# Batching the four weighing products of an attention tile, and a separate issue order for every iteration

### What does this kernel compute?

```python
x = x + L0_attn(ln(x))          # A1: 16 heads of 8, causal softmax attention, LoRA weights
x = x + L0_xattn(ln(x), ctx)    # A2: causal linear attention, features elu(.)+1, normalised by cumsum of q features
x = x + L0_ffn(ln(x))           # F3: 8 experts of width 256, silu-gated, top 2
x = x + L1_attn(ln(x))          # L4: 16 heads of 64, linear attention, gated
x = x + L1_xattn(ln(x), ctx)    # A5: 16 heads of 8, softmax attention over ctx, with a mask
x = x + L1_ffn(ln(x))           # F6: 8 experts of width 512, relu, top 1
```

### What does the change do?

The weighing products move to one step at the end of the attention on TensorE. The steps in which they stood stay as empty steps. In the linear attention the wait ahead of the product `z_out` is now explicit. The six strings for each engine become eighteen, one for each iteration, the first and the last among them.

```diff
@@ run
-            front, turn_1, turn_2, back = FRONT[engine], TURN_1[engine], TURN_2[engine], BACK[engine]
-            in_turn("", A1(e, a1, 0))
+            order = iter(ORDER[engine])
+            in_turn(next(order), A1(e, a1, 0))
...
             for u in range(B - 2):
-                in_turn(front, A1(e, a1, u + 2), A2(e, a2, u + 1), F3(e, f3, u))
+                in_turn(next(order), A1(e, a1, u + 2), A2(e, a2, u + 1), F3(e, f3, u))
...
             for u in range(B - 2):
-                in_turn(back, L4(e, l4, u + 2), A5(e, a5, u + 1), F6(e, f6, u, f6_banks))
+                in_turn(next(order), L4(e, l4, u + 2), A5(e, a5, u + 1), F6(e, f6, u, f6_banks))
@@ pe_attention, softmax
                 for i in range(NI - 1):
-                    weigh(i)
                     yield
@@ pe_attention, linear
                     last.then_inc(s["st_out"], 1)
                     yield
                     if i == 2:
-                        e.wait_ge(s["p_ready"], NI * (n - 1) + 2)
-                        weigh(0)
                         yield
-                for i in (1, 2):
-                    weigh(i)
-                    yield
+                yield
+                yield
                 e.wait_ge(s["qrow_ready"], n)
+                e.wait_ge(s["p_ready"], NI * (n - 1) + 3)
                 e.matmul(PS[:, b0, 0:D], s["mask_t"], s["qrow"][:], start=True, stop=True).then_inc(s["z_out"], 1)
                 yield
-            weigh(NI - 1)
+            if not s["soft"]:
+                e.wait_ge(s["p_ready"], NI * (n - 1) + 2)
+            for i in range(NI):
+                weigh(i)
             yield
```

The strings of TensorE for a front iteration and for a back iteration, before, and those of the first front and the second back iteration after:

```diff
 front, 0 = A1, 1 = A2, 2 = F3
-"20201002112100002202002000202112210011211211021012012"
+"20200102111200020202002022001110201210201112120121011202"
 back, 0 = L4, 1 = A5, 2 = F6
-"1121021020202211202102002012202201020012101101120011212101"
+"1121102020202212001202120201200022012212021011111100210101021"
```

More of the change, by code:

```diff
@@ L48 @@
 }
[L51 to L85, removed]
+ORDER = {
+    "pool": [
+        "00",
+        "0011",
+        "202011",
+        "201201",
+        "220101",
+        "201201",
+        "201120",
+        "202011",
+        "220101",
+        "120210",
+        "112200",
+        "120021",
+        "122001",
+        "112200",
+        "122001",
+        "112200",
+        "1100",
+        "00",
+    ],
+    "dve": [
+        "0000000000000000000",
+        "00111011111110001000101110100001111011000",
+        "220102102222222222122222202000022101210000202210112122111222112221120021211220212210",
+        "220012102221222222222222002200012102020002022101112122111222111212202202111222102210",
+        "220102022212222122222222220000021022010010202210121211211222111122201220211220212201",
+        "220102120122222222222222220000022101120000202201112122111222122121120210211222102201",
+        "220101202222222222221220022020012202010001202210122112111222112122101022211222012210",
+        "220012022222222122222120020202012202000011202210121212111222112211202120211202201221",
+        "22002012212222222221222202022021211100222001021221110121220111202201100220020000100000112222020",
+        "11201220012212121212020202202120222202200221111210202122200222220200000022000002011222101022",
+        "112201200222212111102002102210021010220010002010002200010022000112201210",
+        "112120200122212201122102020000212102110021000122010200000000002121201012",
+        "112210200222211200220111220100201022211200210001100200000000002112201012",
+        "110221200121222210112202020102001220111021020020010022000000000211220011",
+        "111202020121222210221012200011010022201110002220100200000020020011201210",
+        "112012020222222112100101202011202001210001120002102000020000001212201102",
+        "110101111101100000100100001011111001101110",
+        "00000000000000000000000",
+    ],
+    "act": [
+        "0000000000",
+        "0101111010011000010",
+        "202201012111221002020021002121",
+        "201202021112112002200021201102",
+        "202120021112112000202021021021",
+        "210222001121121000202021210021",
+        "202012021121121002020021220101",
+        "202021021211121000220021202011",
+        "20221200111210102002000200211021020",
+        "121010022020020021120002011210112002",
+        "12101200202000002000112111000112",
+        "12101202002000200021100111001120",
+        "12102010202002000002101110112100",
+        "12101202200020000011011201200101",
+        "12102012000020002021010121010011",
+        "12012120020000002001011121201100",
+        "11010011001000100",
+        "0000000",
+    ],
+    "pe": [
+        "000000000000000000000",
+        "00101011010001100001111100011110001000",
+        "20200102111200020202002022001110201210201112120121011202",
+        "20210001221100022002020002201010112211021012121021012201",
+        "22021000112100020202020022101112020111002102120121001221",
+        "22102000112100002202020002211010021201121021121210102012",
+        "20200012111200002202020000220111220101201112120121001221",
+        "20200012111200020202020002211120012010120121120101212012",
+        "2202010111202020202002200111121021011212010210210020021",
+        "11211020001120102001202100022122112012001121120120120012201",
+        "1121102200012021212202120002000202120022110111111212201200011",
+        "1121102020202212001202120201200022012212021011111100210101021",
+        "1121102020202021220122122002020010221001201111111020121000112",
+        "1121102020202211220120202102022000102211211111102100200101120",
+        "1121102020202212011200212020200012202212210011111100210101210",
+        "1121021202020201220121200020100202102121201111110021021201102",
+        "11101000111010011001100110000001011010110",
+        "00000000000000000000",
+    ],
@@ L278, in run @@
             all_banks = f6_banks + [l4["bank"], l4["bank"] + 1]
-            front, turn_1, turn_2, back = FRONT[engine], TURN_1[engine], TURN_2[engine], BACK[engine]
-            in_turn("", A1(e, a1, 0))
+            order = iter(ORDER[engine])
+            in_turn(next(order), A1(e, a1, 0))
             if second:
                 second()
-            in_turn(START[engine], A1(e, a1, 1), A2(e, a2, 0))
+            in_turn(next(order), A1(e, a1, 1), A2(e, a2, 0))
             if later:
@@ L286, in run @@
             for u in range(B - 2):
-                in_turn(front, A1(e, a1, u + 2), A2(e, a2, u + 1), F3(e, f3, u))
-            in_turn(turn_1, L4(e, l4, 0), A2(e, a2, B - 1), F3(e, f3, B - 2))
-            in_turn(turn_2, L4(e, l4, 1), A5(e, a5, 0), F3(e, f3, B - 1))
+                in_turn(next(order), A1(e, a1, u + 2), A2(e, a2, u + 1), F3(e, f3, u))
+            in_turn(next(order), L4(e, l4, 0), A2(e, a2, B - 1), F3(e, f3, B - 2))
+            in_turn(next(order), L4(e, l4, 1), A5(e, a5, 0), F3(e, f3, B - 1))
             for u in range(B - 2):
-                in_turn(back, L4(e, l4, u + 2), A5(e, a5, u + 1), F6(e, f6, u, f6_banks))
-            in_turn(END[engine], A5(e, a5, B - 1), F6(e, f6, B - 2, all_banks))
-            in_turn("", F6(e, f6, B - 1, all_banks))
+                in_turn(next(order), L4(e, l4, u + 2), A5(e, a5, u + 1), F6(e, f6, u, f6_banks))
+            in_turn(next(order), A5(e, a5, B - 1), F6(e, f6, B - 2, all_banks))
+            in_turn(next(order), F6(e, f6, B - 1, all_banks))
         @block.sync
```

### Where does the old version spend its time?

One profiled execution on the slowest core, in us unless ns is written; L12 is line 12 of the kernel. 1 busy time (PEld: TensorE's weight loads), 2 busy tenths in 40 slices (PEclk: granted clock), 3 DMA queues, 4 the chain that ended last, 5 costly groups with the idle time before them and its releaser, 6 DMA issues.

```text
span 700.7 us, 12531 instructions
## 1 busy us (share of the span) xinstructions
PE 602.0 (86%) x4906; PEld 494.9 (71%) x4936; DVE 459.9 (66%) x1381; ACT 247.1 (35%) x690; POOL 54.1 (8%) x155
## 2 busy tenths in 40 slices
PE   4677788888898898889898998989989899898977
PEld 3354667677686777777767787777877777777766
DVE  1345587878787787879676757737567475773543
ACT  1131242414243433334343433434334443342411
POOL 3010101010100101010101001010010100101000
PEclk9565598989989898999999999999999999998989
DMA  9910000000000000000000000000000000000000
GB/s 343 432 63 1 1 1 2 1 1 0 2 1 1 1 1 1 1 2 1 1 1 1 1 2 4 1 6 0 2 5 1 5 1 5 1 1 5 1 5 5
DMA packets 2715, 16.00 MB, mean 23 GB/s; under 512 B 312, under 2 KB 1472, under 8 KB 2272
## 3 DMA queue, kind: packets, MB, share of 16 engines
q1 hardware_dynamic: 2656, 15.19, 5.4%
HBM read 14.67 MB, written 0.52 MB: 22 GB/s over the span
## 4 chain that ended last, share of the span: by engine, by line
PE 76%; DVE 12%; ACT 5%; issue 4%; POOL 2%; DMA 1%; POOLq 0%; SPq 0%; DVEq 0%; ACTq 0%
PE PS L1019 9%; PE PS L928 9%; PE PS L1026 7%; PE PS L967 5%; PE PS L812 5%; PE PS L818 4%; PE PS L831 4%; PE PS L868 3%; PE PS L934 3%; PE PS L848 3%; DVE a_mx L400 2%; PE PS L863 2%; PE PS L1000 2%; PE PS L904 2%; PE PS L843 2%
## 5 line engine op out<-in xcount | busy, mean ns | idle before, releaser
L928 PE MATMUL PS<-f_xT,in_w 128*128 128x128 f32 x512 | 79.0, 302 | 5.0 <-DVE in_x L526 4.6
L1019 PEld LDWEIGHTS PS<-f_xT,in_w 128*128 128x128 f32 x512 | 67.6, 203 | 14.9 <-issue 5.5
L928 PEld LDWEIGHTS PS<-f_xT,in_w 128*128 128x128 f32 x512 | 69.5, 210 | 12.0 <-DVE in_x L526 9.4
L1019 PE MATMUL PS<-f_xT,in_w 128*128 128x128 f32 x512 | 75.4, 295 | 2.2 <-DVE in_x L649 1.8
L1026 PE MATMUL PS<-in_w,f_work 128*128 128x128 f32 x512 | 69.0, 278 | 0.8 <-DVE f_work L638 0.8
L1026 PEld LDWEIGHTS PS<-in_w,f_work 128*128 128x128 f32 x512 | 63.0, 192 | 9.0 <-issue 7.3
L701 ACT ACTIVATE a_qk<-PS,in_w 128x128 f32<-128x128 f32 x192 | 53.3, 379 | 19.4 <-PE PS L812 14.1
L708 ACT ACTIVATE a_p<-PS 128x512 f32<-128x512 f32 x64 | 37.8, 598 | 62.1 <-PE PS L868 62.1
L638 DVE TENSOR_SCALAR f_work<-PS,in_w 128x128 f32<-128x128 f32 x128 | 36.0, 344 | 29.7 <-PE PS L1019 29.7
L736 ACT ACTIVATE f_work<-PS 128x256 f32<-128x256 f32 x64 | 24.4, 381 | 75.1 <-PE PS L928 74.9
L967 PE MATMUL PS<-in_w,l_xT 128*128 128x512 f32 x96 | 49.0, 608 | 0.0
(11 more groups left out here) (166 smaller groups left out, 1078.6 us busy)
## 6 DMA issues: line engine op xcount, KB each, us to landing
in_w<-in_w_dram SPq DMA_DIRECT2D x1, 4124.0 KB, 33.7
in_w<-in_w_dram SPq DMA_DIRECT2D x1, 3076.0 KB, 16.4
in_w<-in_w_dram SPq DMA_DIRECT2D x1, 3072.0 KB, 22.5
in_w<-in_w_dram SPq DMA_DIRECT2D x2, 772.0 KB, 15.3
in_w<-in_w_dram SPq DMA_DIRECT2D x1, 900.0 KB, 9.6
in_x<-in_x_dram SPq DMA_DIRECT2D x1, 512.0 KB, 5.6
in_ctx<-in_ctx_dram SPq DMA_DIRECT2D x1, 512.0 KB, 7.9
out_dram<-in_x SPq DMA_DIRECT2D x8, 64.0 KB, 1.6
```

The costliest lines, as they stand in the source:

```text
L928: last = e.matmul(PS[:, b0 + x % 2, at:at + T], w[:, x, c, :], s["xT"][:], start=True, stop=True)
L1019: last = e.matmul(PS[:, bank, c * 128:c * 128 + T], s["w"]["w1"][:, x, c, :], s["xT"][:], start=True, stop=True)
```

### How fast was the old version?

| what | value |
|---|---|
| time, median of 3 runs (lowest to highest) | 700.19 us (698.63 to 700.35) |
| the profiled execution: time, span | 702.54 us, 700.7 us |
| granted TensorE clock, mean | 0.91 |
| PE, matmuls | 602.0 us busy (86%), x4906 |
| DVE | 459.9 us (66%), x1381 |
| ACT | 247.1 us (35%), x690 |
| POOL | 54.1 us (8%), x155 |
| chain that ended last, by engine | PE 76%; DVE 12%; ACT 5%; issue 4%; POOL 2%; DMA 1% |
| weighing products, line 831, matmul | 35.4 us in 768 records, mean 298 ns |

### Faster or slower?

The edit cost 1.4% of the run time.

The changed kernel takes 710.41 us (median of 5 runs, 705.62 to 711.12) against 699.89 us before (median of 5, 697.59 to 700.35). The ratio is 1.0137, 95% interval 1.0104 to 1.0169: slower by about 10 us, where 692 us was forecast and 703 us was the upper end of the range. The profiled execution took 705.62 us (span 703.8 us); it is the fastest of the five, so the trace shows the loss smaller than the median does.

A forecast was written before the change was run, and what follows sets the result against it. The prediction took TensorE to bound both long stretches, with VectorE close behind in the front. Its sum was 700 - 6 (front and turning) - 2 (back) + 2 (stall) - 2 (orders) = 692 us, range 682 to 703 us.

The forecast's parts named there:

- TensorE bounds the long stretches, and batching saves interruptions: Front and back iterations: TensorE busy 213 of 250 and 250 of 270 us; entering a weighing group costs 0.13 us, leaving 0.19.
- 0.8 us for each front iteration, 6 us with the turning ones: Six front and two turning iterations: 0.4 us from fewer weighing groups plus 0.4 us from fewer narrow blocks, in each.
- 2 us for one group instead of two: Six back iterations: going from two weighing groups to one saves 0.3 us each, or 2 us together.
- a stall of 0.3 to 0.6 us an iteration: Back iterations: four weighings behind the last scores wait for ScalarE's last two exponentials, 0.3 to 0.6 us each, cancelling 2 us.
- The new orders are worth a gain of 2 us: Orders per iteration may shorten or lengthen TensorE's idle time, 37 us front and 20 us back; 2 us of gain allowed.
- The other side, 705 us: Every iteration's batched weighings wait about 1 us, new orders delay VectorE in front: 705 us; chance of slower 0.19.
- the 8 us of gain: Whole kernel: the forecast gain from 700 to 692 us, which the case for 705 us said would be undone.

### Why the prediction missed

**The main cause.** The changed kernel took 710.41 us against 699.89 us. The second iteration, in which only two streams run, A1 (the softmax attention) on tile 1 and A2 (the linear attention) on tile 0, got new orders that make one attention wait for the other. With those four strings alone in the kernel before, it took 713.64 us against 700.81 us; with them alone put back in the changed kernel, it took 694.86 us, ratio 0.993 to before. In the traces, the stretch from the preceding output product to the iteration's last residual is 36.64 us before and 49.25 us after. A1 is a chain of about a dozen hand-offs between TensorE, VectorE and ScalarE, and each engine takes its instructions in the written order. In the changed kernel ScalarE copies A1's k at 52.59 us, behind A2's q, k and two exponentials, and VectorE splits it at 56.95 us, behind A2's first features; TensorE waits 6.86 us. Then TensorE has A2's first scores between A1's and waits 2.36 us more. The stretch cut at five points shows where the time went (us; the last column is the changed kernel with A1's copy, split and scores let through):

| from one point to the next | before | changed | strings put back | A1 let through |
|---|---|---|---|---|
| output product of tile 0 to the first product of A1 tile 1 | 3.18 | 4.65 | 3.19 | 4.66 |
| to its first scores | 8.46 | 15.27 | 8.12 | 8.94 |
| to the product of its negated maxima | 4.31 | 9.09 | 4.31 | 5.60 |
| to its last score step | 5.50 | 5.69 | 5.69 | 5.69 |
| to the last residual | 15.19 | 14.55 | 12.91 | 15.91 |

The 12.6 us are lost ahead of the last score step: 1.5 us because VectorE normalises A1's tile behind A2's, 6.8 us by the late copy and split, and 4.8 us with A2's scores and features among A1's, a part of it at a lower clock (behind the wait of 6.86 us, eight score records of A1 take 1.12 us, and before they took 0.67 us). A1's weighings also come behind A2's output product, when no other work is left, but the part behind the last score step is not longer than before (14.55 against 15.19 us); against the order put back it is 1.6 us longer. Letting A1's copy and split go first gave back 4.0 us (706.43 us), and letting its scores go through as well brought the kernel to 700.45 us beside a 702.14 us kernel before.

The Trainium skill, in "TensorE: Matmul & The Clock Gate" (section "Architectural detail: the array is 16× 32×32, not 1× 128×128"), says that ScalarE and VectorE are strict first-in, first-out queues. By that rule a step that is ready cannot pass one that waits, and the trace agrees: A1's k products started at 46.40 us and were done at 48.31 us, ScalarE stood idle for 1.42 us until A2's q was there at 49.37 us, and the copy of A1's k came at 52.59 us.

**Step by step.**

- *TensorE bounds the long stretches, and batching saves interruptions: two groups of weighings in a front iteration for five, two blocks of narrow products fewer.* The direction was right: batching alone, with every string as before, took 695.07 us, ratio 0.9924. The first front iteration of the changed kernel shows the two groups and two blocks fewer, though the blocks go from nine to seven and not from eight to six. The price of a group was right too: 32 records in one group take 1.01 us on the chain, 0.13 us of entering and 0.22 us for each eight. The Trainium skill, in "TensorEngine Tiling (Array Packing)" (section "Key Properties"), says that changing the tiling mode drains the engine; the 0.13 us on entering and 0.19 us on leaving a group (a down product behind one takes 0.64 us, and 0.45 us elsewhere) agree with a cost of that kind.
- *0.8 us for each front iteration, 6 us with the turning ones.* Mis-sized. At the same granted clock of 0.90 and 0.91 the iteration went from 37.42 and 37.39 us to 37.15 and 37.24 us, 0.15 to 0.27 us. In these two iterations TensorE's wait for VectorE's sums of the experts' outputs grew from 1.4 to 2.5 us, 0.5 us an iteration: saved time became waiting on the expert chain. That the forecast gain of 6 us lies near the 5.7 us measured with batching alone is luck in part. In the profiled execution the last four front iterations ran at a granted clock of 0.95 to 1.00 and took 35.6 to 35.9 us, and the second iteration, for which the forecast counted nothing, was 1.4 us shorter. The share of each in the median was not separated.
- *In the back, 2 us for one group instead of two, and a stall of 0.3 to 0.6 us an iteration, which eats them.* The stall is there: the four weighings behind the second score pass took 1.66 us against 1.08 us unhindered. But it came with new strings under which the 0.67 us wait ahead of that pass went, and six back iterations are 3.6 us shorter (260.09 to 256.49 us). Batching alone, whose weighings stand later and show no such stall (32 records in 1.08 us), left the six as they were (259.65 us), so the 2 us of gain did not show either.
- *The new orders are worth a gain of 2 us.* This is the step that failed. It was priced by the idle time of TensorE in the front and back iterations, and nothing was worked out for the second iteration, whose strings the change also replaced. There they cost 12.6 us in the trace and 12.8 us in the run that changed nothing else. In all the other iterations together they are worth nothing that the medians show: 694.86 us with batching and the new strings everywhere but there, 695.07 us with batching and the old strings (the intervals of the two would still hide 2 us). In the two traces they won 3.0 us in the back and lost 2.9 us in the turning iterations (80.02 against 77.17 us, at a clock of 0.93 against 0.97) and 1.4 us in the front (218.86 against 217.48 us, at a clock of 0.92 against 0.95).
- *The other side, 705 us.* It lies nearer to the outcome, but for another reason: it had the batched products wait for the last probabilities in every iteration and the new orders hold VectorE up in the front, and batching by itself made the kernel faster. Undoing the 8 us of gain gives 700 us; the other 5 us had no term.

What stays open: the new strings of the later iterations were not run without batching, A1's late weighing and the late normalisation in the second iteration were not run alone, and the clock differs between executions, so differences of 1 to 3 us between the stretches of two traces are not established by repeated runs.

### What carries over to other kernels?

When each iteration gets its own issue order, price every one, and first the ones with the fewest streams: with two chains of hand-offs and nothing else to fill the gaps, one order cost 12.6 us of a 36.6 us stretch, while fourteen reordered iterations with three streams moved by a few microseconds together. In such a stretch let the chain with more hand-offs (here the softmax attention) go first on every engine, and put the steps of the other into its gaps, not a waiting step of the second between two ready steps of the first; here that gave back about 10 us (710.41 to 700.45 us) in two edits. Compare iterations at the same granted clock before crediting a change with their difference.

### What was not expected of the hardware?

The clock fell at the start of each front iteration of the kernel before, from 1.00 to 0.56 over the next 7.8 us at each of the five starts behind the first, and did not in some of the kernel with batching alone: there the same windows have 0.56, 0.78, 1.00, 0.78 and 1.00. Take the start at 153.2 us before and that at 188.2 us with batching alone: TensorE had just been idle for 2.15 and 2.14 us, waiting for F3's normalisation. Before, the 7.8 us from 153.20 us have a granted clock of 0.56, close to the lower level of 1.2 GHz, and eight gate and up records take 1.85 us (from 155.05 to 156.90). In the batched kernel the 7.8 us from 188.20 us have 1.00, the level of 2.4 GHz, and the same eight take 0.97 us (from 189.76 to 190.73). A wait of the same length was followed by the fall in one case and not in the other; what decides it was not found. The price is about 1.5 us an iteration (37.2 against 35.7 us).

Score products of different quadrants run side by side. TensorE in a front iteration of the kernel with the second iteration's strings put back:

```profile
133.55 0.69 PE L931 MATMUL PS<-a_qks 24*128 24x128 f32 x12
...
136.35 0.66 PE L931 MATMUL PS<-a_qks 24*128 24x128 f32 x4
136.94 1.08 PE L877 MATMUL PS<-a_p,a_v 128*32 128x128 f32 x32
```

Twelve products of three quadrants take 0.69 us, and four products of one quadrant 0.66 us. The same section of the Trainium skill's "TensorEngine Tiling (Array Packing)", "Key Properties", says that different tiles can run in parallel, which these rows show. Three score steps next to each other cost what one costs, which an order can use.
